# Reordering VectorE's maxima and moving transposes one slot earlier in the second attention

## The chip, the cores and the metric

One NeuronCore of a Trainium2 chip runs the whole program. Its engines work side by side, each on its own list of instructions in the order in which they were written, and are kept in step by semaphores: TensorE (PE, matmuls and the loads of their weights), VectorE (DVE), ScalarE (ACT), GpSimd (POOL) and SyncE (SP), which issues the DMAs. Results of matmuls land in PSUM, whose banks have to be emptied by DVE or ACT before they are written again. The metric is the device time of one execution in microseconds. The kernel before takes 2018.22 us, the median of three runs (2015.51 to 2018.62).

## The reference

A decoder layer on x of shape (4, 512, 512) in float32: layer norm and residual around each of four parts.

```python
x = x + attn_a(layernorm(x))   # 32 query heads of 16, 8 key/value heads, rotary embedding, causal
x = x + ffn(layernorm(x))      # 4-bit codes with row scales, rank-32 correction, silu(gate) * up, down
x = x + attn_b(layernorm(x))   # 32 heads of 16, biases on q, k, v and the output, causal
x = x + ffn(layernorm(x))

# attn_b, for each batch of 512 tokens
q, k, v = x @ Wq.T + bq, x @ Wk.T + bk, x @ Wv.T + bv
scores  = where(causal, q @ k.T / sqrt(16), -inf)      # per head
out     = (softmax(scores) @ v) @ Wo.T + bo
```

Only the part attn_b (names with `ab_` in the profile) is touched by the change. All its matmuls that carry accuracy are done with operands split into a high and a low part, and q and k are split into three bfloat16 parts.

## The kernel before

The four parts run one after the other, each as a phase with its own semaphores. Inside an attention phase everything is laid on a grid of *slots*. One batch has 16 steps s (two heads each), and each step has 5 slots i, so 80 slots per batch. In a slot, PE runs one fifth of the step's attention proper:

- `exp_scores`: one or two matmuls of transposed scores (L997), which ACT turns into probabilities (L748) and POOL cuts off at the diagonal (L626).
- `max_scores` (L959, and the mask matmul L960): the scores of the step two ahead, from which DVE takes the row maxima (`reduce_max`: L848 and L849 for k = 0 and 1, L852 for k = 2 to 5). Slots 0 to 3 have k = 0 to 3, slot 4 has k = 4 and 5. In `ab` the maxima have 2 PSUM banks, so maximum k takes the bank of k - 2, and in slot 4 maximum 5 waits for the reduction of maximum 3.
- in slot 2 the transposes of the split maxima (L982), which DVE copies out in slot 3 (`max_rows`, L861); in slot 4 of every second step the product with v (L1014).

Between them stand the *tasks* of the tables PLAN_B and HEAD_B, given as (slot, kind, batch offset, unit, token tile). X transposes a normalised token tile, P projects it to q, k and v of a unit of 8 heads (L247, 12 matmuls and one of the bias), T transposes the staged q and k (L1088, two parts: p = 0 in the task's slot, p = 1 in the next), F transposes the context of four heads (L1022), C a context tile (L1033), O is the output projection. A unit is 4 steps, 20 slots. P of the next unit stands in its slots 0, 2, 4 and 6 and T in 5, 7, 9 and 11; F stands in slot 17 and every tenth from there, so in slot 2 of every odd step.

The results of all tasks go through 3 PSUM banks, `ab_tasks`. `Timetable.names` lists the tasks in the order of the slots and, in a slot, in the order of the plan with T last; the n-th of the list has bank n mod 3, so each task waits in `Banks.take` until the task three before it in that list has been emptied. PE runs the tasks of one slot in another order: F, then X, C, P and O, then T.

What follows a P: in the next slot ACT copies the high part (L732) and v (L737), and DVE takes the remainder (`remainder`, L837, tile `ab_rest`), which frees the bank. In the second slot after it ACT makes the middle part (L762), and POOL the low part (L652, L654) and the copies of the parts for q and k (L636 to L639). When these are done (`replicated`), T may run. In the slot after T.0 DVE copies its result into the stacks (`stack_out`, L493), after T.1 ACT does. After F comes `finish` on DVE (L867, L872, tile `ab_ctx`).

The order on each engine is thus written out by a Python loop over the slots, the function `part` of each engine. For DVE it is, in each slot: max_rows (slot 3), finish, stack_out, X and C, O, remainder, then the slot's maxima (`maxima_of`), then layer norm statistics and normalising (`tokens_of`).

Of the kernel before, what the change touches and what calls it, by code (L numbers as in the profile page):

```python
# [25 lines left out]
BATCH, T, D = 4, 512, 512  # L26
# [335 lines left out]
def attention(nc, phase, name, consts, x_dram, y_dram, w_dram, kv_heads, units, plan, head,  # L362
# [4 lines left out]
    rope, biased = rope_dram is not None, bias_dram is not None  # L367
# [22 lines left out]
    with ExitStack() as ctx:  # L390
# [28 lines left out]
        region = sb("region", [P, 2 * 2 * SUB * EW], F32)  # L419
# [58 lines left out]
        def unit(s):  # L478
            return s // STEPS
# [5 lines left out]
        def heads(s, i):  # L485

            h = 2 * (s % STEPS) + i
            return h, HU + h // rep, h // rep

        def stack_out(copy, eng, where, u, t, p):  # L490
            n = min(8, NST - 8 * p)
            src = banks.read(eng, where, ("T", u, t, p)).bitcast(BF16)[0:STK, 0:n * P]
            copy(stacks[0:STK, u % 2, 8 * p:8 * p + n, t * P:(t + 1) * P],  # L493
                 src.rearrange("p (h t) -> p h t", t=P)).then_inc(banks.is_free(where, ("T", u, t, p)), 1)
# [273 lines left out]
        def _(dve):  # L768
# [87 lines left out]
            def max_rows(b, s):  # L856

                dve.wait_ge(rows_filled.sem, rows_filled.at(b, s + 1))
                src = av[MAXROW:MAXROW + 3, :].bitcast(BF16)
                h, _, _ = heads(s, 0)  # L860
                dve.tensor_copy(stacks[MAXROW:MAXROW + 3, unit(s) % 2, h:h + 2, :],  # L861
                                src.rearrange("p (h t) -> p h t", t=T)).then_inc(rows_made.sem, 1)
# [12 lines left out]
            def maxima_of(region, b, s, i):  # L875
                ahead, ks = MAXIMA_AT[i]
                if (after := following(region, b, s, ahead)) is not None:
                    for k in ks:
                        reduce_max(*after, k)

            def tokens_of(region, pos, b0):
                stats_ahead, _, norm_ahead = x_ahead(region)
                for _, bb, _, t in table.started(region, pos + stats_ahead, 0, "X"):
                    statistics(b0 + bb, t)
                for _, bb, _, t in table.started(region, pos + norm_ahead, 0, "X"):
                    normalise(b0 + bb, t)

            def part(region, where, b0):
                for pos, step in enumerate(region[0]):
                    if region is table.head:  # L890
                        if pos == FIRST_W:
                            first_weights()
                        if pos in OTHER_W:
                            other_weights(OTHER_W.index(pos))
                    if step is not None:
                        bs, s, i = step
                        b = b0 + bs
                        if i == ROWS_AT and (after := following(region, b, s, 1)) is not None:
                            max_rows(*after)
                    for _, bb, _, n in table.started(region, pos, 1, "F"):  # L900
                        finish(where, b0 + bb, n)
                    for _, u, t, p in table.turned(region, pos, 1):
                        if p == 0:
                            stack_out(dve.tensor_copy, dve, where, u, t, p)
                    for kind, bb, _, t in table.started(region, pos, 1, "X", "C"):
                        src, tok = banks.read(dve, where, (kind, 0, t, 0)), slice(t * P, (t + 1) * P)
                        if kind == "X":
                            src = src.rearrange("p (f t) -> p f t", f=KD)
                            dve.wait_ge(xhi_made.sem, xhi_made.at(b0 + bb, t + 1))
                            lo, hi = xt[:, LO, :, tok], xt[:, HI, :, tok]  # L910
                        else:
                            dve.wait_ge(chi_made.sem, chi_made.at(b0 + bb, t + 1))
                            lo, hi = ct[:, LO, t, :], ct[:, HI, t, :]
                        dve.tensor_tensor(lo, src, hi.bitcast(F32), ALU.subtract)\
                           .then_inc(banks.is_free(where, (kind, 0, t, 0)), 1)
                    for _, bb, _, t in table.started(region, pos, 1, "O"):
                        y = banks.read(dve, where, ("O", 0, t, 0))
                        dve.wait_ge(res_loaded[t % 2].sem, res_loaded[t % 2].at(b0 + bb, 16 * (t // 2 + 1)))
                        dve.tensor_tensor(res[:, t % 2, :], y, res[:, t % 2, :], ALU.add)\
                           .then_inc(banks.is_free(where, ("O", 0, t, 0)), 1)  # L920
                    for _, bb, u, t in table.started(region, pos, 1, "P"):

                        dve.wait_ge(v_hi.sem, v_hi.at(b0 + bb, u * NT + t + 1))
                        if rope:
                            rotate(where, b0 + bb, u, t)
                        else:
                            remainder(where, b0 + bb, u, t)
                    if step is not None:
                        maxima_of(region, b, s, i)
                    tokens_of(region, pos, b0)  # L930
                    if rope:
                        for _, bb, u, t in table.started(region, pos, 2, "P"):
                            remainder(where, b0 + bb, u, t)
                    if step is None:
                        if region is table.head and region[0][pos + 1] is not None:
                            for k in range(6):
                                reduce_max(0, 0, k)
                            max_rows(0, 0)
                            for k in range(FIRST):
                                reduce_max(0, 1, k)  # L940
# [635 lines left out]
def late(first, step, kind):  # L1576

    every = [first + step * i for i in range(BATCH_SLOTS // step)]
    return [(j % BATCH_SLOTS, kind, -(j // BATCH_SLOTS), 0, i) for i, j in enumerate(every)]


CONTEXT = [*late(16, 10, "F"), *late(33, 20, "C")]
# [7 lines left out]
)  # L1590
PLAN_B = timed(
    *[(20 * (u - 1) + j, "P", 0, u, t) for u in range(1, 4) for t, j in enumerate((0, 2, 4, 6))],
    *late(17, 10, "F"), *late(33, 20, "C"),
    *[(20 * (u - 1) + j, "T", 0, u, t) for u in range(1, 4) for t, j in enumerate((5, 7, 9, 11))],
    *[(j, "O", -1, 0, t) for t, j in enumerate((14, 15, 16, 17))],
    *[(j, "X", 1, 0, t) for t, j in enumerate((50, 53, 56, 59))],
    *[(60 + j, "P", 1, 0, t) for t, j in enumerate((0, 2, 4, 6))],
    *[(60 + j, "T", 1, 0, t) for t, j in enumerate((5, 7, 9, 11))],
)
HEAD_A = timed(  # L1600
    *[(3 + t, "X", 0, 0, t) for t in range(NT)],
# [73 lines left out]
```

## Time and profile before

| | us | share of the span |
|---|---|---|
| profiled execution | 2018.22 | |
| its span | 2016.2 | |
| PE busy (weight loads 1273.1) | 1760.3 | 87% |
| DVE busy | 1200.0 | 60% |
| ACT busy | 928.3 | 46% |
| POOL busy | 741.0 | 37% |

The span goes from the first to the last instruction. Busy time is the time in which an engine executes; waiting for a semaphore is not busy. Matmuls are pipelined, so the spans of two in a row overlap in the timeline, and the start of the next one tells more than the end. In a timeline row the bracket at the end has the idle time of that engine ahead of the instruction and what ended it. A row with x3 holds three instructions. The clock is the one granted to TensorE, where 1.00 is 2.4 GHz.

### The profile page before, as it was taken

The page shows a single profiled execution, that of the slowest core. Times are in us where ns is not written, and L with a number is a line of the kernel's source. Part 1 is how long each engine was busy: PE and PEld are TensorE (multiplying, and loading weights), DVE is VectorE, ACT ScalarE, POOL GpSimd, SP SyncE. Part 2 cuts the span into 40 slices and gives each one's busy share as a digit, 9 for nine tenths or more (in the row PEclk, how much of TensorE's full clock was granted, in tenths as well). Part 3 has the DMA queues.
Part 4 walks back from the last instruction along what each step waited for, and adds up shares of the span by engine and source line. Part 5 has one row for each costly group of instructions (what it writes and reads, how often), then busy time and mean ns, then how long its engine had stood idle before and what let it go on. Part 6 is the DMA issues. An engine that isn't in the chain of part 4 may idle for free. (4 is left out here: it accounts for less than half of the span.)

```text
span 2016.2 us, 35959 instructions
## 1 busy us (share of the span) xinstructions
PE 1760.3 (87%) x12624; PEld 1273.1 (63%) x12624; DVE 1200.0 (60%) x2474; ACT 928.3 (46%) x1740; POOL 741.0 (37%) x2278
## 2 busy tenths in 40 slices
PE   5988989989866999996598899889899875999997
PEld 4555656666545777784466666666667644787785
DVE  5787687786637655543455755665655635654543
ACT  3455555554524454541345544454453534544532
POOL 3455454454421221222355445554454521321311
PEclk8899999999987999998699999999999996999999
DMA  2000100100006311011200100100001006311010
GB/s 106 1 1 2 62 4 12 54 1 22 22 32 192 96 53 63 0 42 44 99 1 1 33 27 7 33 1 33 22 2 43 2 27 185 99 63 63 0 42 21
DMA packets 47033, 81.27 MB, mean 40 GB/s; under 512 B 6666, under 2 KB 18570, under 8 KB 46868
## 3 DMA queue, kind: packets, MB, share of 16 engines
q1 hardware_dynamic: 46868, 79.13, 12.3%
q8 instruction: 96, 1.57, 0.3%
q14 instruction: 69, 0.57, 0.1%
HBM read 62.34 MB, written 16.78 MB: 39 GB/s over the span
## 5 line engine op out<-in xcount | busy, mean ns | idle before, releaser
L247 PE MATMUL f_ring<-f_xt,f_codes 128*128 128x512 f32 (+1 forms) x1408 | 361.5, 399 | 6.6 <-DVEq L1395 5.5
L247 PEld LDWEIGHTS f_ring<-f_xt,f_codes 128*128 128x128 f32 (+1 forms) x1408 | 264.4, 188 | 76.3 <-DVEq L1395 6.2
L1253 POOL TENSOR_TENSOR f_ht<-f_work,f_ht 128x512 fp32r<-128x512 f32 (+1 forms) x88 | 114.5, 1305 | 473.1 <-ACT f_ht L1313 473.1
L748 ACT ACTIVATE aa_region<-aa_scores 128x512 f32<-128x512 f32 x320 | 185.1, 598 | 107.9 <-PE aa_scores L997 105.9
L748 ACT ACTIVATE ab_region<-ab_scores 128x512 f32<-128x512 f32 x320 | 184.7, 608 | 103.2 <-PE ab_scores L997 101.9
L626 POOL TENSOR_SCALAR_AFFINE_SELECT ab_region<-ab_region 128x128 f32<-128x128 f32 x512 | 137.9, 292 | 194.5 <-ACT ab_region L748 194.2
L1406 DVE TENSOR_TENSOR f_work<-f_ring,f_work 128x512 f32<-128x512 f32 (+1 forms) x176 | 120.6, 690 | 145.7 <-ACT f_work L1302 117.3
L1302 ACT ACTIVATE f_work<-f_ring,f_scales 128x512 f32<-128x512 f32 (+1 forms) x176 | 120.5, 685 | 171.5 <-PE f_ring L247 171.0
L959 PE MATMUL ab_maxima<-ab_stacks 96*128 96x128 bf16 (+3 forms) x512 | 144.6, 309 | 49.6 <-DVE ab_nmax L852 45.5
L247 PE MATMUL f_ring<-f_dcodes,f_ht 128*128 128x512 f32 (+1 forms) x704 | 176.0, 404 | 10.2 <-DVE f_down_x L1376 9.3
L626 POOL TENSOR_SCALAR_AFFINE_SELECT aa_region<-aa_region 128x128 f32<-128x128 f32 x512 | 137.8, 297 | 103.4 <-ACT aa_region L748 102.5
L852 DVE TENSOR_REDUCE aa_nmax<-aa_maxima 128x1 f32<-128x384 f32 (+1 forms) x256 | 149.9, 616 | 27.7 <-PE aa_maxima L960 26.3
L247 PEld LDWEIGHTS f_ring<-f_dcodes,f_ht 128*128 128x128 f32 (+1 forms) x704 | 133.0, 192 | 48.4 <-DVE f_down_x L1376 12.8
L852 DVE TENSOR_REDUCE ab_nmax<-ab_maxima 128x1 f32<-128x384 f32 (+1 forms) x256 | 150.4, 618 | 15.2 <-PE ab_maxima L960 14.3
L247 PE MATMUL ab_tasks<-ab_w,ab_xt 128*128 128x384 f32 x768 | 153.0, 348 | 4.7 <-DVE ab_bias L780 4.7
L959 PE MATMUL aa_maxima<-aa_stacks 96*128 96x128 bf16 (+3 forms) x512 | 141.7, 314 | 12.6 <-DVE aa_nmax L852 7.5
L247 PEld LDWEIGHTS ab_tasks<-ab_w,ab_xt 128*128 128x128 f32 x768 | 134.3, 192 | 9.6 <-issue 8.0
L837 DVE TENSOR_TENSOR ab_rest<-ab_tasks,ab_staged 128x256 f32<-128x256 f32 x64 | 27.1, 424 | 183.8 <-ACT ab_v L737 183.8
L997 PE MATMUL aa_scores<-aa_stacks 99*128 99x512 bf16 (+3 forms) x512 | 125.7, 308 | 4.4 <-DVE aa_stacks L861 2.9
L997 PE MATMUL ab_scores<-ab_stacks 99*128 99x512 bf16 (+3 forms) x512 | 123.6, 303 | 2.2 <-ACT ab_region L748 1.2
L959 PEld LDWEIGHTS ab_maxima<-ab_stacks 96*128 96x128 bf16 x512 | 49.9, 98 | 94.4 <-DVE ab_nmax L852 73.3
L960 PE MATMUL aa_maxima<-mask_qk,identb 128*128 128x128 bf16 x512 | 109.4, 226 | 0.0
(185 smaller groups left out, 3445.8 us busy)
## 6 DMA issues: line engine op xcount, KB each, us to landing
f_x<-mid SPq DMA_DIRECT2D x32, 256.0 KB, 4.1
f_raw<-mid SPq DMA_DIRECT2D x32, 256.0 KB, 4.1
f_raw<-in_gate_q SPq DMA_DIRECT2D x10, 512.0 KB, 5.9
f_raw<-in_up_q SPq DMA_DIRECT2D x10, 512.0 KB, 4.3
f_raw<-in_down_q SPq DMA_DIRECT2D x10, 512.0 KB, 3.8
aa_x<-in_x SPq DMA_DIRECT2D x16, 256.0 KB, 3.6
aa_res<-in_x SPq DMA_DIRECT2D x16, 256.0 KB, 2.8
mid<-aa_res SPq DMA_DIRECT2D x16, 256.0 KB, 2.0
```

What stands on the lines that cost most here:

```text
L247: mm = pe.matmul(out, w, x, start=start and i == 0, stop=stop and i == len(pairs) - 1)
L626: last = pool.affine_select(out=chunk[:, at:at + P], in_=chunk[:, at:at + P], compare_op=ALU.is_ge, fill=0.0, base=0, pattern=[[1, P]], ch ...
L748: act.activation(probs[:, s // 2 % 2, SUB * (s % 2) + i, :], scores[:, sbk, :], ACT.Exp, scale=0.25).then_inc(scores_freed[sbk].sem, 1)
L837: dve.tensor_tensor(split_cols(dst), split_cols(src), staged[:, t, :, SLOT_HI, :], ALU.subtract)\
L852: last = dve.tensor_reduce(nm[:, qt, h:h + 1], src[:, 0:(qt + 1) * P], AX_X, ALU.max, negate=True)
L959: pe.matmul(out, lhs, rhs, start=True, stop=False, skip_group_check=True)
L960: return pe.matmul(out[:, diag:diag + P], identb[:], mask[:], start=False, stop=True, skip_group_check=True)
L997: mm = pe.matmul(scores[:, sbk, at:at + n], st[:, hk, kb * P:(kb + 1) * P], st[:, h, kb * P:T], start=True, stop=True)
L1253: pool.tensor_tensor(ht[0:r, LO, n, :], hid[0:r, n % 2, :], ht[0:r, HI, n, :].bitcast(F32), ALU.subtract).then_inc(hid_lo.sem, 1)
L1302: act.activation(scaled[0:r, j, :], src, ACT.Identity, scale=scales[0:r, j, n:n + 1])\
L1406: dve.tensor_tensor(dst, src, scaled[0:r, j, :], ALU.add)\
```

## The change

In the phase `ab` (the branch without rotary embedding) DVE takes the slot's maxima right after max_rows, ahead of finish, stack_out, X and C, O and the remainder, and does statistics and normalising after stack_out. In PLAN_B, T moves from slots 5, 7, 9, 11 of a unit to 4, 6, 8, 10 and F from slot 17 to 16 of its series; C stays where it was (`CONTEXT` holds F from 16 on and C from 33 on). The table for the head of the phase, the phase `aa` and the feed-forward phases keep their order.

```diff
--- before.py
+++ after.py
@@ -897,11 +897,15 @@
                         b = b0 + bs
                         if i == ROWS_AT and (after := following(region, b, s, 1)) is not None:
                             max_rows(*after)
+                        if not rope:
+                            maxima_of(region, b, s, i)
                     for _, bb, _, n in table.started(region, pos, 1, "F"):
                         finish(where, b0 + bb, n)
                     for _, u, t, p in table.turned(region, pos, 1):
                         if p == 0:
                             stack_out(dve.tensor_copy, dve, where, u, t, p)
+                    if not rope:
+                        tokens_of(region, pos, b0)
                     for kind, bb, _, t in table.started(region, pos, 1, "X", "C"):
                         src, tok = banks.read(dve, where, (kind, 0, t, 0)), slice(t * P, (t + 1) * P)
                         if kind == "X":
@@ -925,10 +929,10 @@
                             rotate(where, b0 + bb, u, t)
                         else:
                             remainder(where, b0 + bb, u, t)
-                    if step is not None:
-                        maxima_of(region, b, s, i)
-                    tokens_of(region, pos, b0)
                     if rope:
+                        if step is not None:
+                            maxima_of(region, b, s, i)
+                        tokens_of(region, pos, b0)
                         for _, bb, u, t in table.started(region, pos, 2, "P"):
                             remainder(where, b0 + bb, u, t)
                     if step is None:
@@ -1590,12 +1594,12 @@
 )
 PLAN_B = timed(
     *[(20 * (u - 1) + j, "P", 0, u, t) for u in range(1, 4) for t, j in enumerate((0, 2, 4, 6))],
-    *late(17, 10, "F"), *late(33, 20, "C"),
-    *[(20 * (u - 1) + j, "T", 0, u, t) for u in range(1, 4) for t, j in enumerate((5, 7, 9, 11))],
+    *CONTEXT,
+    *[(20 * (u - 1) + j, "T", 0, u, t) for u in range(1, 4) for t, j in enumerate((4, 6, 8, 10))],
     *[(j, "O", -1, 0, t) for t, j in enumerate((14, 15, 16, 17))],
     *[(j, "X", 1, 0, t) for t, j in enumerate((50, 53, 56, 59))],
     *[(60 + j, "P", 1, 0, t) for t, j in enumerate((0, 2, 4, 6))],
-    *[(60 + j, "T", 1, 0, t) for t, j in enumerate((5, 7, 9, 11))],
+    *[(60 + j, "T", 1, 0, t) for t, j in enumerate((4, 6, 8, 10))],
 )
 HEAD_A = timed(
     *[(3 + t, "X", 0, 0, t) for t in range(NT)],
```

On DVE, in the second step of a unit in which P has run in slot 1 (L493 is a stack copy, L837 the remainder of a P, L852 a large reduction, L861 max_rows, L867 and L872 finish). Before:

```order
L493 COPY ab_stacks<-ab_tasks 96x8x128
L848 TENSOR_REDUCE ab_nmax<-ab_maxima 128x1
L849 TENSOR_REDUCE ab_nmax<-ab_maxima 128x1
L837 TENSOR_TENSOR ab_rest<-ab_tasks,ab_staged 128x256
L852 TENSOR_REDUCE ab_nmax<-ab_maxima 128x1
L861 COPY ab_stacks<-ab_av 3x1024
L867 RECIPROCAL ab_rden<-ab_tasks 128x16
L872 TENSOR_TENSOR ab_ctx<-ab_tasks,ab_rden 128x4x64
L493 COPY ab_stacks<-ab_tasks 96x8x128
L852 TENSOR_REDUCE ab_nmax<-ab_maxima 128x1 x3
```

After:

```order
L493 COPY ab_stacks<-ab_tasks 96x8x128
L837 TENSOR_TENSOR ab_rest<-ab_tasks,ab_staged 128x256
L848 TENSOR_REDUCE ab_nmax<-ab_maxima 128x1
L849 TENSOR_REDUCE ab_nmax<-ab_maxima 128x1
L852 TENSOR_REDUCE ab_nmax<-ab_maxima 128x1
L867 RECIPROCAL ab_rden<-ab_tasks 128x16
L872 TENSOR_TENSOR ab_ctx<-ab_tasks,ab_rden 128x4x64
L493 COPY ab_stacks<-ab_tasks 96x8x128
L837 TENSOR_TENSOR ab_rest<-ab_tasks,ab_staged 128x256
L861 COPY ab_stacks<-ab_av 3x1024
L852 TENSOR_REDUCE ab_nmax<-ab_maxima 128x1 x3
```

Finish, the stack copy of T1.0 and the remainder of P3 now stand between the reduction of k = 2 and max_rows; before, the remainder stood ahead of that reduction and finish and the stack copy behind max_rows. The first remainder of the piece after, P2's, stood ahead of the piece before.

On PE, the same step, from the context transpose (before L1022, now L1026) or the projection (L247) on; L1088 is now L1092, L959 and L960 are L963 and L964, L997 is L1001. Before:

```order
L247 MATMUL ab_tasks<-ab_w,ab_xt 128x384 x12
L247 MATMUL ab_tasks<-ab_bias,ab_sel 128x384
L1088 MATMUL ab_tasks<-identb,ab_staged 96x128 x8
L997 MATMUL ab_scores<-ab_stacks 128x384
L997 MATMUL ab_scores<-ab_stacks 128x128
L982 MATMUL ab_av<-identb,ab_nparts 3x128 x8
L959 MATMUL ab_maxima<-ab_stacks 128x384
L960 MATMUL ab_maxima<-mask_qk,identb 128x128
L1022 MATMUL ab_tasks<-identf,ab_avs 128x128 x4
L1088 MATMUL ab_tasks<-identb,ab_staged 96x128 x8
L997 MATMUL ab_scores<-ab_stacks 128x384
```

After:

```order
L1026 MATMUL ab_tasks<-identf,ab_avs 128x128 x4
L247 MATMUL ab_tasks<-ab_w,ab_xt 128x384 x12
L247 MATMUL ab_tasks<-ab_bias,ab_sel 128x384
L1092 MATMUL ab_tasks<-identb,ab_staged 96x128 x8
L1001 MATMUL ab_scores<-ab_stacks 128x384
L1001 MATMUL ab_scores<-ab_stacks 128x128
L986 MATMUL ab_av<-identb,ab_nparts 3x128 x8
L963 MATMUL ab_maxima<-ab_stacks 128x384
L964 MATMUL ab_maxima<-mask_qk,identb 128x128
L1092 MATMUL ab_tasks<-identb,ab_staged 96x128 x8
L1001 MATMUL ab_scores<-ab_stacks 128x384
```

The context transpose has gone from behind the third maximum to ahead of the projection, and the staged transposes stand one slot earlier: the one behind the projection is T1.0 (before T0.1), the one behind the third maximum is T1.1 (before T1.0).

## Rows read from the trace of the kernel before

**Rows 1.** Head of the page: span and instructions.
```profile
span 2016.2 us, 35959 instructions
```

**Rows 2.** Busy time by stretch: length, busy (x) PE, PEld, DVE, ACT, POOL, clock, DMA, GB/s.
```profile
1012.00:1560.00 548.00, 494.82 (x4448) 358.02 (x4448) 327.12 (x723) 267.59 (x590) 266.34 (x977) 0.99 0.06 19
1296.42:1333.49 37.07, 33.55 (x322) 23.98 (x321) 22.32 (x49) 19.55 (x45) 19.32 (x72) 1.00 0.04 13
```

**Rows 3.** Waits from 1012 to 1560, PE's and DVE's: total us, times, longest.
```profile
PE ab_maxima L959 <- DVE ab_nmax L852: 38.5, 40, 2.0
PE ab_tasks L1088 <- DVE ab_rest L837: 7.4, 12, 0.6
...
DVE ab_rest L837 <- ACT ab_v L737: 157.8, 55, 4.7
```

**Rows 4.** Timeline of PE, one unit: start, length, line, form, idle before.
```profile
1300.22 0.22 PE L960 MATMUL ab_maxima<-mask_qk,identb 128*128 128x128 bf16 x1
...
1301.60 0.39 PE L959 MATMUL ab_maxima<-ab_stacks 96*128 96x512 bf16 x1 [0.67 <-DVE ab_nmax L852]
...
1310.45 0.61 PE L1088 MATMUL ab_tasks<-identb,ab_staged 128*96 128x128 bf16 x8
...
1311.92 0.22 PE L960 MATMUL ab_maxima<-mask_qk,identb 128*128 128x128 bf16 x1
...
1313.20 0.62 PE L1088 MATMUL ab_tasks<-identb,ab_staged 128*96 128x128 bf16 x8 [0.62 <-DVE ab_rest L837]
...
1314.11 0.61 PE L1088 MATMUL ab_tasks<-identb,ab_staged 128*96 128x128 bf16 x8
...
1314.99 0.22 PE L960 MATMUL ab_maxima<-mask_qk,identb 128*128 128x128 bf16 x1
1316.11 0.39 PE L959 MATMUL ab_maxima<-ab_stacks 96*128 96x512 bf16 x1 [0.90 <-DVE ab_nmax L852]
...
1316.40 0.61 PE L1088 MATMUL ab_tasks<-identb,ab_staged 128*96 128x128 bf16 x8
...
1317.35 0.61 PE L1088 MATMUL ab_tasks<-identb,ab_staged 128*96 128x128 bf16 x8
1317.79 0.38 PE L997 MATMUL ab_scores<-ab_stacks 99*128 99x512 bf16 x1
```

**Rows 5.** Timeline of PE, the unit's last step.
```profile
1326.93 0.22 PE L960 MATMUL ab_maxima<-mask_qk,identb 128*128 128x128 bf16 x1
...
1329.74 0.39 PE L959 MATMUL ab_maxima<-ab_stacks 96*128 96x512 bf16 x1 [1.21 <-DVE ab_nmax L852]
```

**Rows 6.** Timeline of DVE in the same unit.
```profile
1312.63 0.42 DVE L837 TENSOR_TENSOR ab_rest<-ab_tasks,ab_staged 128x256 f32<-128x256 f32 x1 [3.08 <-ACT ab_v L737]
1312.97 0.55 DVE L852 TENSOR_REDUCE ab_nmax<-ab_maxima 128x1 f32<-128x384 f32 x1
1313.55 0.70 DVE L861 COPY ab_stacks<-ab_av 3x1024 bf16<-3x1024 bf16 x1
1314.28 0.26 DVE L867 RECIPROCAL ab_rden<-ab_tasks 128x16 f32<-128x16 f32 x1
...
1314.91 0.68 DVE L493 COPY ab_stacks<-ab_tasks 96x1024 bf16<-96x1024 bf16 x1
1315.51 1.77 DVE L852 TENSOR_REDUCE ab_nmax<-ab_maxima 128x1 f32<-128x384 f32 x3
...
1327.19 0.56 DVE L852 TENSOR_REDUCE ab_nmax<-ab_maxima 128x1 f32<-128x384 f32 x1 [0.71 <-PE ab_maxima L960]
```

**Rows 7.** Timeline of ScalarE in the unit's second step.
```profile
1311.09 1.01 ACT L493 COPY ab_stacks<-ab_tasks 96x1024 bf16<-96x1024 bf16 x1 [2.18 <-PE ab_tasks L1088]
...
1314.08 0.60 ACT L748 ACTIVATE ab_region<-ab_scores 128x512 f32<-128x512 f32 x1 [0.98 <-PE ab_scores L997]
```

**Rows 8.** Timeline of GpSimd in the unit's second step.
```profile
1315.05 0.43 POOL L652 TENSOR_TENSOR ab_staged<-ab_rest,ab_staged 128x128 bf16<-128x128 f32 x1 [1.25 <-ACT ab_staged L762]
...
1316.72 0.29 POOL L639 COPY ab_staged<-ab_staged 128x128 bf16<-128x128 bf16 x1
```


## The prediction

> **What bounds the kernel now.** I read the page's head first: a span of 2016.2 us [rows 1]; the execution itself took 2018.22, so 2.0 us lie around the span, and 2018.22 is also the median of the three runs shown. The edited branch is `if not rope`, and the edited table is PLAN_B: only the second attention (names `ab_`) changes, whose steady part starts at about 1012 us. So the next view is busy time by stretch. From 1012 to 1560 TensorE (PE) is busy 494.8 of 548 us, VectorE (DVE) 327, ScalarE 268, GpSimd 266, at a granted clock of 0.99 [rows 2]. PE sets the pace and has 53 us of idle time. The waits name it: 38.5 us in 40 waits are PE's `ab_maxima` matmul waiting for a DVE maximum, 7.4 us in 12 are a staged transpose waiting for `ab_rest` [rows 3]. DVE itself sits 157.8 us in front of `ab_rest`, waiting for ScalarE's copy of v, with the maxima queued behind it [rows 3]. That is what the first part of the edit goes for.
>
> The work repeats every 37.07 us in a unit of four steps (20 slots) that projects four token tiles P0 to P3 and turns them with eight transposes T0.0 to T3.1 [rows 2]. I call the steps A, B, C, D. PE waits at four places of it: the sixth maximum k5 of A (0.67 us), T1.0 in B (0.62), k5 of B (0.90), k5 of D (1.21) [rows 4, 5]. k5 takes the bank of k3; `ab_maxima` has two.
>
> **The terms, per unit.** I walk one unit on PE, DVE, ScalarE and GpSimd with the durations of the rows. Reusable handovers: matmul of a maximum to DVE's reduction 0.26 us (1326.93 to 1327.19) [rows 5, 6]; slot of one L852 reduction 0.58, of `max_rows` (L861) 0.73, of `finish` (L867 and L872) 0.63, of a DVE stack copy (L493) 0.60, reduction k3 to PE's k5 0.60 (1315.51 to 1316.11); from the start of `ab_rest` (L837) to the transpose that waits for it 0.57 (1312.63 to 1313.20) [rows 4, 6].
>
> *Step A, k5.* Before, mask matmul of k3 at 1300.22, k5 at 1301.60: 1.38 us, since the remainder of P1 stood ahead of the reduction. Now 0.26 + 0.60 = 0.86. **-0.52.** The remainder runs 0.6 later; T1.0, which needs it, is a whole step off.
>
> *Step A, last slot, and step B up to k2.* T0.0 moves into A's last slot: +0.44 (1317.35 to 1317.79) [rows 4], taken back below. In B, the context transpose F moves from slot 2 to slot 1, ahead of k2: +0.44. F takes the bank of T0.0, whose stack copy now stands behind k0 on DVE: 0.26 + 0.58 (I put the two small reductions of k0 at one large one) + 0.68 + 0.04 = 1.56 us from k0's mask matmul, and PE reaches F after 0.06 + 0.95 = 1.01 (1316.40 to 1317.35). +0.55. P3 then finds its bank free. Up to k2: **+0.91** with A's -0.52 in it.
>
> *Step B from k2 on.* Here is the turn. Before, the remainder of P3 ran on DVE ahead of k2. Now four things stand behind k2's reduction in one slot: `finish`, the stack copy of T1.0, the remainder of P3, all ready long before. DVE is idle until PE has run k2, since P3, T1.0 and eight small transposes lie ahead of it. And T1.1, which now stands right behind k2 on PE, takes P3's bank: the banks go round in threes in the order of the table, P3, F, T1.0, T1.1, so each waits for the third before it. T1.1 starts at 0.26 + 0.58 + 0.63 + 0.60 + 0.57 = 2.64 us after k2's mask matmul, where PE is ready at 0.06: a wait of 2.6. T2.0 follows 0.91 later at 3.55 (1313.20 to 1314.11), k5 0.94 after that at 4.49 (0.88 to the mask matmul of 1314.99, then 0.06), T2.1 at 4.78 (0.29, 1316.11 to 1316.40), and PE is ready for T3.0 at 5.73 (0.95). k5 doesn't wait: DVE has reduced k3 by 4.2.
>
> T3.0 is now four slots behind P3, not five, and needs GpSimd's replication of P3's tile. The chain to it: T1.1 at 2.64; ScalarE's stack copy starts 0.64 later (1310.45 to 1311.09) and takes 1.01, now ahead of the exponential of B's slot 3; from that exponential to GpSimd's first subtraction 0.97 (1314.08 to 1315.05); six GpSimd operations 1.96 (1315.05 to 1317.01) [rows 4, 7, 8]. Sum 7.22, T3.0 at 7.25, a wait of 1.5, and C's second slot starts at 7.69. Before, the same stretch took 1317.79 - 1311.92 = 5.87 [rows 4]. **+1.82.** Bounds of this term: if DVE were never late, T1.1 would start at 0.06 and the stretch would shrink by the two waits, -1.5; with both waits it is +1.8. I take the upper end because every link of it is a row, and the idle time ahead of L837 in B (3.08 us) [rows 6] shows that the three tasks can't slip ahead of k2: DVE runs what is written, and now waits for k2 there.
>
> *Step C.* It has one transpose less behind k2, but DVE still needs 0.26 + 0.58 + 0.73 + 0.60 = 2.17 from k2 to k5, and T3.1 only filled that time. Between -0.44 and 0; I take 0, since 2.17 is longer than what PE has left there.
>
> *Step D.* k2 to k5 took 2.81 (1326.93 to 1329.74) [rows 5]. Now again 0.26 + 0.58 + 0.63 + 0.73 + 0.60 = 2.80. The two edits undo each other: putting maxima ahead would have moved `finish` behind k3, but F a slot earlier puts it into slot 2, between k2 and `max_rows`. F's 0.44 now lies ahead of k2: 0 to 0.44, of which I take **+0.2**.
>
> A regular unit: 0.91 + 1.82 + 0 + 0.2 = **+2.93 us**.
>
> **The sum.** 15 units carry projections. Five are regular: 14.7. Three carry the output projections and have no wait at D's k5: 2.73 each, 8.2. In three (the next batch's first unit) the table gives T1.1 the bank of F, freed by `finish` 1.0 us earlier, while F waits 0.45 longer for P2's remainder: about 2.4 each, 7.2. Three carry the layer norm of the next batch; there DVE's statistics of a token tile now stand ahead of P3's remainder in B, where before they came later and held up the next reduction. No row above has their length, so they may cost or save about a microsecond against a regular unit: bounds 1.5 to 4, I take 2.5, 7.5. The first unit has no F in B and another order of banks: about 0. The last steps without projections: +0.2. Together **+37.8 us**, 2018.2 + 37.8 = **2056**. Nothing is added or removed on any engine, SP's queue and all DMAs keep their order, and the first attention and both feed-forward stages keep theirs, so all other time stays.
>
> **Two rules of the Trainium skill.** The waits for DVE's reductions are 38.5 us of PE's 53 idle [rows 2, 3], and the edit starts the reductions sooner. The Trainium skill (Perfetto Trace Analysis, Optimization Strategy) says to find the gaps of the busiest engine and make what they wait for start sooner; by that alone the 38.5 us are the prize and the sum is negative. Against it, the same page (same section) says that a gap that repeats can mean too few buffers. By it a new order only picks which of the few PSUM banks is late, and what I forecast is of that kind. The trace agrees with the second so far: all four waits of the unit are waits for a bank.
>
> **The rivals.** (1) *Faster.* The waits for k3's reduction go and no bank of a task takes their place: A -0.52 and B's 0.90, so -1.4 per unit, 15 times: -21 us, 1997. For it: 38.5 of 53 us idle have that name. It decides at T1.1 of B: it holds if P3's remainder is done before PE gets there, against which stand the 2.64 us above. (2) *Slower, but by half.* T1.1 waits, but GpSimd's chain ends before PE needs T3.0; 1.5 us per unit drop out over 14 units: about +17, 2035. For it: before, the replication ended at 1317.01 and T3.0's slot began only at 1317.79 [rows 4, 8]. (3) *The clock falls.* The granted clock is 0.99 over the stretch with waits of up to 2.0 us [rows 2, 3]; waits of 2.6 are new. If a tenth of the 548 us ran at the lower level, 1.2 GHz, PE's 49 us in it would double: 2056 + 49 = 2105. The Trainium skill (TensorE: Matmul & The Clock Gate, Part 1) has it that an idle stretch puts TensorE back to half its clock. (4) *No change*: what A and B lose and gain cancels, 2018.
>
> **How the numbers follow.** Forecast 0.73, (1) 0.08, (2) 0.12, (3) 0.04, (4) 0.03. Over 0.2% (4 us, about what a measurement of this kernel can tell from no change) faster 0.08, within 0.03, slower 0.89. The range is 2030 to 2070: the units with unknown parts and a term of 0.9 us either way per unit give 2043 to 2069, and it reaches down to take in rival 2.
>
> **What would show it.** In the new trace: PE's staged transpose waits some 2.6 us once per unit for DVE's `ab_rest` (or, in three units, 1.6 for `ab_ctx`), and 1.5 us for GpSimd's `ab_staged`; A's k5 wait falls from 0.67 to about 0.15; B's k5 wait is gone; D's stays at 1.2; the unit lasts 40.0 instead of 37.07. DVE's idle time ahead of `ab_rest` turns into idle time ahead of `ab_nmax`. The forecast is wrong if T1.1 doesn't wait, or if the unit keeps below 37.

## The result, and the profile after

The changed kernel takes 2066.77 us (median of 4 runs, 2063.78 to 2073.09) against 2017.56 (4 runs) of the kernel before: a ratio of 1.0249, with a 95% interval of 1.0222 to 1.0276. It is slower by 49 us. The forecast was 2056 with a range of 2030 to 2070. The profiled execution took 2070.07 us, the one before 2018.22. Head of the page after, beside [rows 1]:

```profile
span 2068.0 us, 35964 instructions
...
PE 1787.6 (86%) x12624; PEld 1293.8 (63%) x12624; DVE 1200.0 (58%) x2474; ACT 935.2 (45%) x1740; POOL 745.5 (36%) x2278
```

The span grew by 51.8 us. Busy time by stretch, the columns as in [rows 2]: the whole second attention, and three short pieces of it, one full-clock piece and the two kinds of piece in which the clock was down:

```profile
1012.00:1640.00 628.00, 552.00 (x4741) 399.86 (x4740) 347.28 (x765) 290.13 (x627) 287.17 (x1044) 0.95 0.05 16
1240.00:1244.80 4.80, 4.40 (x37) 3.81 (x37) 1.11 (x4) 2.48 (x7) 2.25 (x8) 1.00 0.01 3
1247.00:1252.20 5.20, 5.16 (x47) 3.99 (x48) 3.00 (x5) 3.12 (x5) 2.54 (x9) 0.67 0.00 0
1264.40:1268.30 3.90, 3.75 (x15) 3.14 (x16) 2.01 (x5) 0.60 (x1) 1.55 (x7) 0.56 0.00 0
```

The granted clock is 0.95 where it was 0.99 [rows 2]; in the last two pieces it is near half, so most of each ran at 1.2 GHz. PE's waits from 1012 to 1640 (total us, times, longest), to be read against [rows 3]:

```profile
PE ab_maxima L963 <- DVE ab_nmax L852: 29.2, 43, 2.1
PE ab_tasks L1092 <- DVE ab_rest L837: 26.4, 11, 3.4
PE ab_tasks L1026 <- DVE ab_stacks L493: 4.9, 11, 0.5
...
PE ab_tasks L1092 <- DVE ab_ctx L872: 3.8, 3, 1.3
PE ab_tasks L1092 <- POOL ab_staged L639: 3.1, 4, 1.0
```

The wait that the edit attacked shrank; the wait of a staged transpose for `ab_rest` grew from 7.4 us in 12 to 26.4 in 11. Step B of a regular unit on PE (start, length, line, form, idle before), to be read against [rows 4]:

```profile
1244.62 0.22 PE L964 MATMUL ab_maxima<-mask_qk,identb 128*128 128x128 bf16 x1
...
1247.04 0.70 PE L1092 MATMUL ab_tasks<-identb,ab_staged 128*96 128x128 bf16 x8 [2.20 <-DVE ab_rest L837]
...
1250.21 0.63 PE L963 MATMUL ab_maxima<-ab_stacks 96*128 96x512 bf16 x1
...
1251.78 0.61 PE L1092 MATMUL ab_tasks<-identb,ab_staged 128*96 128x128 bf16 x8
1252.22 0.38 PE L1001 MATMUL ab_scores<-ab_stacks 99*128 99x512 bf16 x1
```

The first row is k2's mask matmul, the second T1.1 with its wait of 2.20, the third k5, now without a wait, the fourth T3.0, the fifth C's second slot. The large maximum takes 0.63 here and 0.39 in [rows 4]: that is the lowered clock. DVE in the same microseconds shows what T1.1 waited for; compare [rows 6]:

```profile
1244.88 0.56 DVE L852 TENSOR_REDUCE ab_nmax<-ab_maxima 128x1 f32<-128x384 f32 x1 [3.77 <-PE ab_maxima L964]
1245.36 0.25 DVE L867 RECIPROCAL ab_rden<-ab_tasks 128x16 f32<-128x16 f32 x1
1245.64 0.42 DVE L872 TENSOR_TENSOR ab_ctx<-ab_tasks,ab_rden 128x256 f32<-128x256 f32 x1
1245.98 0.68 DVE L493 COPY ab_stacks<-ab_tasks 96x1024 bf16<-96x1024 bf16 x1
1246.58 0.41 DVE L837 TENSOR_TENSOR ab_rest<-ab_tasks,ab_staged 128x256 f32<-128x256 f32 x1
```

DVE sat 3.77 us in front of k2's reduction with three finished tasks queued behind it, among them the remainder (L837) that frees T1.1's bank. Before, the 3.08 us of idle time stood ahead of L837 itself. GpSimd's last operation of the replication for T3.0, and step D on PE (mask matmul of k2, then k5), beside [rows 5]:

```profile
1251.34 0.30 POOL L639 COPY ab_staged<-ab_staged 128x128 bf16<-128x128 bf16 x1
```
```profile
1261.74 0.22 PE L964 MATMUL ab_maxima<-mask_qk,identb 128*128 128x128 bf16 x1
...
1264.56 0.61 PE L963 MATMUL ab_maxima<-ab_stacks 96*128 96x512 bf16 x1 [1.49 <-DVE ab_nmax L852]
```

**The balance.** The places of the loss come out of one measure, used in all that follows: the time from the first transpose of `ab_nparts` of one step to that of the next. From the first of these 64 to the last it is 627.2 us before and 678.7 after, 51.5 more, which is the whole growth of the span. In a regular unit:

```
stretch          A to B   B to C   C to D   D to A       unit
before            14.5      7.8      7.2      7.6        37.1
after             15.4    9.6-9.9    7.3    7.6 or 9.1   40.0 to 41.5
```

In 8 units D to A is longer by about 1.5 us than in units of the same kind (six times 9.1 for 7.6, twice 10.4 for 8.8), because PE runs at half clock after k5. Without these 8 x 1.5 = 12 us, 39.5 remain, where the terms of the sum had made 37.8. More of the lowered clock is in the 39.5: some 5 us, in B and C, which the part on the clock below works out.

### The profile page after: what moved, and what is told of

The parts are those of the page before. It is cut to its first block and busy times, and to the rows that moved or that the text cites. A ratio compares the mean times of both kernels' runs of the same rounds, so it can differ in the third digit from the quotient of the medians.

```text
span 2068.0 us, 35964 instructions
## 1 busy us (share of the span) xinstructions
PE 1787.6 (86%) x12624; PEld 1293.8 (63%) x12624; DVE 1200.0 (58%) x2474; ACT 935.2 (45%) x1740; POOL 745.5 (36%) x2278
## 5 line engine op out<-in xcount | busy, mean ns | idle before, releaser
L247 PE MATMUL f_ring<-f_xt,f_codes 128*128 128x512 f32 (+1 forms) x1408 | 361.3, 399 | 6.6 <-DVEq L1399 5.5
L247 PEld LDWEIGHTS f_ring<-f_xt,f_codes 128*128 128x128 f32 (+1 forms) x1408 | 264.4, 188 | 76.3 <-DVEq L1399 6.2
L852 DVE TENSOR_REDUCE ab_nmax<-ab_maxima 128x1 f32<-128x384 f32 (+1 forms) x256 | 152.5, 621 | 137.7 <-PE ab_maxima L964 134.6
L247 PE MATMUL f_ring<-f_dcodes,f_ht 128*128 128x512 f32 (+1 forms) x704 | 176.0, 405 | 10.3 <-DVE f_down_x L1380 9.3
L963 PE MATMUL ab_maxima<-ab_stacks 96*128 96x128 bf16 (+3 forms) x512 | 151.6, 325 | 37.8 <-DVE ab_nmax L852 33.7
L247 PE MATMUL ab_tasks<-ab_w,ab_xt 128*128 128x384 f32 x768 | 161.9, 362 | 5.4 <-DVE ab_bias L780 4.7
L852 DVE TENSOR_REDUCE aa_nmax<-aa_maxima 128x1 f32<-128x384 f32 (+1 forms) x256 | 150.0, 617 | 26.2 <-PE aa_maxima L964 24.8
L247 PEld LDWEIGHTS f_ring<-f_dcodes,f_ht 128*128 128x128 f32 (+1 forms) x704 | 133.0, 192 | 48.6 <-DVE f_down_x L1380 12.9
L963 PE MATMUL aa_maxima<-aa_stacks 96*128 96x128 bf16 (+3 forms) x512 | 139.4, 309 | 12.6 <-DVE aa_nmax L852 7.5
L247 PEld LDWEIGHTS ab_tasks<-ab_w,ab_xt 128*128 128x128 f32 x768 | 143.5, 205 | 10.7 <-issue 8.0
L1001 PE MATMUL ab_scores<-ab_stacks 99*128 99x512 bf16 (+3 forms) x512 | 130.9, 319 | 0.7 <-ACT ab_region L748 0.5
L848 DVE TENSOR_REDUCE ab_nmax<-ab_maxima 128x1 f32<-128x128 f32 x128 | 36.8, 287 | 156.8 <-PE ab_maxima L964 155.7
L1001 PE MATMUL aa_scores<-aa_stacks 99*128 99x512 bf16 (+3 forms) x512 | 123.8, 303 | 4.4 <-DVE aa_stacks L861 2.9
L1092 PE MATMUL ab_tasks<-identb,ab_staged 128*96 128x128 bf16 x1024 | 89.0, 237 | 41.7 <-DVE ab_rest L837 29.0
L964 PE MATMUL ab_maxima<-mask_qk,identb 128*128 128x128 bf16 x512 | 112.4, 231 | 0.0
```

The source lines that it names most:

```text
L247: mm = pe.matmul(out, w, x, start=start and i == 0, stop=stop and i == len(pairs) - 1)
L848: dve.tensor_reduce(nm[:, 0, h:h + 1], src[:, 0:P], AX_X, ALU.max, negate=True)
L852: last = dve.tensor_reduce(nm[:, qt, h:h + 1], src[:, 0:(qt + 1) * P], AX_X, ALU.max, negate=True)
L963: pe.matmul(out, lhs, rhs, start=True, stop=False, skip_group_check=True)
L964: return pe.matmul(out[:, diag:diag + P], identb[:], mask[:], start=False, stop=True, skip_group_check=True)
L1001: mm = pe.matmul(scores[:, sbk, at:at + n], st[:, hk, kb * P:(kb + 1) * P], st[:, h, kb * P:T], start=True, stop=True)
```

## The experiments

Eleven kernels were run on the chip, each beside the kernel before. Medians of the kernel before were 2018.5 to 2020.1 us beside them, and ratios carry 95% intervals.

**The three parts, alone and in pairs.** The edit has three parts: the order on DVE (maxima ahead of the tasks), the transposes T a slot earlier, the context transposes F earlier (CONTEXT). First the order alone; from the changed kernel, PLAN_B is put back:

```
-    *CONTEXT,
-    ... "T", 0, u, t) ... enumerate((4, 6, 8, 10))],
+    *late(17, 10, "F"), *late(33, 20, "C"),
+    ... "T", 0, u, t) ... enumerate((5, 7, 9, 11))],
```

Expected:

> VectorE's new order with PLAN_B of the kernel before. Theory 1 (the loss is the meeting of the order with the earlier transposes, at the PSUM bank of P3, and with the earlier F, at the bank of k3): T1.0 waits about 0.9 us for P3's remainder, as before or a little longer, the waits at k5 shrink (A 0.67 to 0.15, B gone, D 1.21 to about 0.6), 2 us less per unit: about 1988 us, faster than before. Theory 2 (the new order of VectorE costs by itself, since remainders come later): 2030 or more. Theory 3 (the granted clock falls wherever waits shift): between.

Measured: 2019.3 us, 1.0001 [0.9985, 1.0016]. No change, where 31 us less had been expected (1988). "Why the order alone gives nothing" below says what became of them. Then the transposes alone and the context alone (order as before, one line of PLAN_B changed), and both lines together with the old order:

> T one slot earlier, VectorE's order and F of the kernel before. Theory 1: P3's remainder is ahead of k2, T1.1 finds its bank free, only T3.0 waits about 1 us for GpSimd: about 2013 us, within 10 of before. Theory 4 (the transposes stand too early for their data, whatever VectorE's order is): 30 us or more above before, 2045 and up.

> F one slot earlier, all else as before. Theory 1: finish runs while VectorE would wait for k2, D's k5 wait falls from 1.21 to about 0.6, F's 0.44 us move ahead of k2: about 2009 us, range 2000 to 2018. Were F's move the cost: above 2025.

> Both moves of PLAN_B, VectorE's order as before: the change without its first hunk. Theory 1: no wait for P3's remainder at T1.1 (at most 0.3 us), T3.0 waits about 1.5 us for GpSimd, D gains: about 2017 us, range 2005 to 2030. Theory 4: near the changed kernel, 2050 to 2067.

Measured: 2013.59 us, 0.9975 [0.9956, 0.9995]; 2017.49 us, 0.9994 [0.9977, 1.0011]; 2010.63 us, 0.9951 [0.9934, 0.9968]. The two edits of the table are worth 0.5% by themselves. By the balance the phase is 7.9 us shorter (619.3), and the three units with the layer norm carry it: 39.6 us each where it was 42.1 to 43.0, while a regular unit goes from 37.1 to 36.9. About 1.7 us of that is the clock, which fell in two of these three units before and in none with the edits. Last the new order with one of them each:

> The changed kernel with F back in its old slot: VectorE's new order and the earlier T. Theory 1 (T1.1 waits for P3's remainder, which stands behind k2): the wait is there, but without finish ahead of the remainder, 1.5 instead of 2.2 us; T3.0 waits for GpSimd or the clock falls in its place; D's step as in the order alone. 1.2 us per unit: about 2037 us, up to 2050 with the clock. If F's move were what costs (theory 5): about 2015.

> The changed kernel with T back in its old slots: VectorE's new order and the earlier F. Theory 1: the bank of P3 now goes to T1.0, which waits for finish and P3's remainder behind k2, about 2.0 us, but there is one transpose less ahead of it and T3.0 has a slot more: about 2027 us, range 2018 to 2040. If T's move is needed for all of the loss: 2020 or less.

Measured: 2053.29 us, 1.0172 [1.0152, 1.0192], and 2045.46 us, 1.0136 [1.0113, 1.0159]. The eight corners in one table:

```
                    old order      new order
old PLAN_B          1 (before)     1.000
T earlier           0.998          1.017
F earlier           0.999          1.014
both                0.995          1.025 (after)
```

No part costs anything alone. The loss is in the meeting of the new order with either earlier task. Both totals lie above what was expected (2037, at most 2050; 2027, at most 2040). The two waits themselves were foreseen: in most units T1.1 waits 1.1 us with the transposes (1.5 expected), and T1.0 waits 1.7 us with the context (2.0 expected). Not foreseen were a wait of a projection for `ab_rest`, 0.7 us in 15 units, with the transposes, and with the context six D to A that are longer by 1.5 to 1.9 us, and C to D of 7.9 for 7.2. Waits of PE from 1012 to 1640 in the order with the transposes:

```profile
PE ab_maxima L963 <- DVE ab_nmax L852: 26.2, 52, 1.2
PE ab_tasks L1092 <- DVE ab_rest L837: 20.3, 15, 2.4
PE ab_tasks L1092 <- POOL ab_staged L639: 11.7, 11, 1.1
PE ab_tasks L247 <- DVE ab_rest L837: 10.3, 15, 0.7
```

Here the waits for `ab_rest` and for GpSimd that the forecast named are seen at T1.1 and T3.0, up to 2.4 and 1.1 us, at a granted clock of 0.99 over these 628 us.

**Why the order alone gives nothing.** I had expected -1.4 us per unit or more, since k3's reduction comes sooner. Step D of the order alone, PE and then DVE:

```profile
1325.74 0.39 PE L963 MATMUL ab_maxima<-ab_stacks 96*128 96x512 bf16 x1 [0.59 <-DVE ab_nmax L852]
...
1326.96 0.23 PE L963 MATMUL ab_maxima<-ab_stacks 96*128 96x128 bf16 x1 [0.56 <-DVE ab_nmax L852]
```
```profile
1323.80 0.56 DVE L852 TENSOR_REDUCE ab_nmax<-ab_maxima 128x1 f32<-128x384 f32 x1 [0.71 <-PE ab_maxima L964]
1324.39 0.70 DVE L861 COPY ab_stacks<-ab_av 3x1024 bf16<-3x1024 bf16 x1
1325.12 0.56 DVE L852 TENSOR_REDUCE ab_nmax<-ab_maxima 128x1 f32<-128x384 f32 x1
1325.60 0.25 DVE L867 RECIPROCAL ab_rden<-ab_tasks 128x16 f32<-128x16 f32 x1
1325.88 0.42 DVE L872 TENSOR_TENSOR ab_ctx<-ab_tasks,ab_rden 128x256 f32<-128x256 f32 x1
1326.22 1.28 DVE L852 TENSOR_REDUCE ab_nmax<-ab_maxima 128x1 f32<-128x512 f32 x2
```

k5's wait falls from 1.21 [rows 5] to 0.59, and the next k0 waits 0.56 for k4's reduction, which `finish` (L867, L872) now holds up. DVE has the same row of work between two points at which PE meets it; moving `finish` behind k3 hands the wait to the next maximum. D to A is 7.6 us in both. In the balance A to B falls to 14.0 and B to C to 7.6, but C to D rises to 7.8, and the step after each output projection lasts 10.8 for 9.7.

**Which slot does it.** The changed kernel, with the maxima put back behind the tasks in slot 2 alone (TRANSPOSE_AT is 2):

```
-                        if not rope:
+                        if not rope and i != TRANSPOSE_AT:
                             maxima_of(region, b, s, i)
 ...
+                    if not rope and step is not None and i == TRANSPOSE_AT:
+                        maxima_of(region, b, s, i)
```

> The changed kernel, but in slot 2 of each step VectorE keeps the order of before, so that finish, the stack copy of T1.0 and P3's remainder stand ahead of k2 again; in the other four slots the maxima stay first. Theory 1: nearly the whole loss goes, T1.1 waits 0.3 us at most, D's k5 about 0.9: about 2010 us, within 8 of the plan alone. Theory 6 (the loss is spread over all slots by the later remainders and stack copies): 2045 or more.

Measured: 2019.94 us, 1.0003 [0.9988, 1.0018]. The new order in one slot of five carries 47 us, about what the whole change costs. Waits of PE, 1012 to 1640:

```profile
PE ab_maxima L965 <- DVE ab_nmax L852: 28.1, 53, 0.9
PE ab_tasks L1094 <- POOL ab_staged L639: 13.8, 12, 1.2
PE ab_tasks L1028 <- DVE ab_stacks L493: 4.9, 11, 0.5
```

The wait for `ab_rest` at T1.1 has gone from the top, B to C is 7.3, and T3.0's wait for GpSimd is there. It stays 9 us above the table edits with the old order (2010.63), so the new order in the other slots costs a little too: 0.1 to 0.7 us per unit, and 2.0 in one, where the clock fell after D's k5. F's wait for a stack copy (4.9 us in 11) is a part of it; the rest I have not settled.

**Which of the tasks in slot 2.** The changed kernel, with only P3's remainder put ahead of k2 there, `finish` and the stack copy left behind it:

```
                             max_rows(*after)
                         if not rope:
+                            if i == TRANSPOSE_AT:
+                                remainders(region, pos, where, b0)
                             maxima_of(region, b, s, i)
 ...
-                    for _, bb, u, t in table.started(region, pos, 1, "P"): ...
+                    if rope or step is None or step[2] != TRANSPOSE_AT:
+                        remainders(region, pos, where, b0)
```

> The changed kernel, but in slot 2 VectorE takes P3's remainder ahead of k2; finish and the stack copy of T1.0 stay behind k2. Theory 1 in its narrow form (the bank of P3 at T1.1 is the loss in step B): T1.1 doesn't wait, B's k5 waits 1.0 us instead, B's step falls from 9.7 to about 7.3, D's stays at 7.6 or 9.1 by the clock: about 2030 us, range 2025 to 2042. If finish and the stack copy behind k2 count as much as the remainder: 2050 or more.

Measured: 2044.3 us, 1.0125 [1.0099, 1.015]. In regular units B to C drops from 9.6 to 7.1 us, the whole loss of B from k2 on. So the remainder is what costs there, as the second term has it. The total lies just above the range expected (2025 to 2042). In the next batch's first units B to C stays at 8.5: there T1.1 takes the bank of F, and `finish` still stands behind k2 (1.3 us, three times). The units with layer norm keep most of their length too (B to D 20.0 to 21.1). A to B stays at 15.4 and D to A at 7.6 or 9.1. Waits of PE, 1012 to 1640, those for maxima and for `ab_ctx` now first:

```profile
PE ab_maxima L965 <- DVE ab_nmax L852: 43.2, 57, 2.1
PE ab_tasks L1094 <- DVE ab_ctx L872: 9.1, 14, 1.3
```

**What the clock costs.** The changed kernel, with matmuls put into the two long waits: eight ahead of T1.1, five ahead of k5 in each fourth step but the first such of a batch. They write to a bank of the scores that is free and overwritten by the next scores matmul, so nothing computed changes.

```
+            def keep_busy(b, s, i, n):
+                c = SUB * s + i + 1
+                pe.wait_ge(scores_freed[c % 2].sem, scores_freed[c % 2].at(b, c // 2))
+                ...
+                for _ in range(n):
+                    pe.matmul(scores[:, c % 2, :], st[0:STK, hk, 0:P], st[0:STK, h, :], start=True, stop=True)
 ...
+                                if not rope and k == 5 and s % 4 == 3 and s > 3:
+                                    keep_busy(b, s, i, 5)
 ...
+                        if not rope and (t, p) == (1, 1) and step is not None:
+                            keep_busy(b, s, i, 8)
```

> The changed kernel with matmuls that nobody reads put into TensorE's two long waits, 8 of 512 columns (1.7 us) ahead of T1.1 and 5 (1.1 us) ahead of D's k5, into the scores bank that is free then; their results are overwritten. If the lower granted clock after these waits costs time (theory 3, as a part): the clock goes back to 0.98 or more, T3.0 now waits about 1.5 us for GpSimd, D's step is 7.6 us throughout instead of 9.1 in eight units: about 2055 us. If the clock costs nothing because waits cover it: 2067, as the changed kernel. If the fillers outlast the waits: above 2067.

Measured: 2057.43 us, 1.0193 [1.0165, 1.0221]: 9 us faster than the changed kernel, with more work on the busiest engine, and near the 2055 expected. Its stretch, its T1.1, T3.0 and D's k5, one unit:

```profile
1012.00:1640.00 628.00, 573.69 (x4988) 404.15 (x4987) 351.31 (x776) 292.86 (x638) 289.11 (x1055) 0.99 0.05 16
...
1248.75 0.65 PE L1103 MATMUL ab_tasks<-identb,ab_staged 128*96 128x128 bf16 x8 [0.47 <-DVE ab_rest L837]
...
1253.33 0.65 PE L1103 MATMUL ab_tasks<-identb,ab_staged 128*96 128x128 bf16 x8 [1.23 <-POOL ab_staged L639]
...
1266.18 0.39 PE L963 MATMUL ab_maxima<-ab_stacks 96*128 96x512 bf16 x1 [0.41 <-DVE ab_nmax L852]
```

The granted clock is 0.99 again. D to A is 7.6 in all regular units but the first, whose k5 was given no matmuls. B to C hardly gains (9.5 for 9.6 to 9.9): with PE at full clock T3.0 arrives early and waits 1.23 us for GpSimd. In the units with layer norm the clock does cost time there. From B to D, the middle unit of three before, the last of three before, then the middle one of the changed kernel and of this one (same columns):

```profile
1268.21:1288.25 20.04, 15.32 (x166) 9.94 (x165) 17.30 (x40) 12.01 (x23) 9.08 (x33) 1.00 0.11 27
1433.49:1454.39 20.90, 16.54 (x166) 11.10 (x165) 17.30 (x40) 12.01 (x23) 9.07 (x33) 0.92 0.15 51
1285.49:1307.22 21.73, 17.11 (x159) 11.42 (x157) 17.39 (x40) 11.09 (x20) 10.06 (x33) 0.84 0.10 26
1285.64:1305.67 20.03, 16.35 (x167) 10.30 (x166) 17.40 (x40) 10.86 (x20) 10.08 (x33) 1.00 0.12 28
```

At full clock this piece lasts 20.0 us before and after. It is 0.9 longer with a clock of 0.92, 1.7 with 0.84.

**Can more be had.** The table edits with the old order, and in slot 3 alone the maxima ahead of the rows and the remainder, against the wait of D's k5:

```
+                        if not rope and i == ROWS_AT:
+                            maxima_of(region, b, s, i)
 ...
-                    if step is not None:
+                    if step is not None and (rope or i != ROWS_AT):
                         maxima_of(region, b, s, i)
```

> A version made from the findings: PLAN_B as changed, VectorE's order of before, but in slot 3 the maximum k3 ahead of max_rows and of P1's remainder. A's k5 wait falls from 0.67 to 0.15, C's 0.58 and most of D's 0.87 go, exp_scores of the next step may wait for max_rows in D: 1.1 us less per unit than the plan alone (2011): about 1996 us, range 1990 to 2008. If VectorE's chain from k2 to k4 is the bound rather than k3's place in it, nothing but A's part: 2003 to 2010.

Measured: 2010.97 us, 0.9956 [0.994, 0.9972], no better than the table edits alone and above the range expected (1990 to 2008). Waits of PE, 1012 to 1640:

```profile
PE ab_maxima L961 <- DVE ab_nmax L852: 14.4, 42, 0.9
PE ab_maxima L961 <- ACT ab_stacks L493: 10.8, 12, 0.9
PE ab_av L1016 <- DVE ab_stacks L861: 6.4, 27, 0.3
```

The waits for maxima fall to 14.4 us (38.4 in the table edits alone), but 10.8 us for ScalarE's stack copy and 6.4 of `ab_av` for the rows are new. Regular units fall from 36.9 to 36.2, and the next step after each output projection lasts 10.6 us for 9.3. The same with T3 one slot later:

> As e10, and T3 stays in its old slots 11 and 12, so that GpSimd's copies of P3's parts have a slot more. The wait of T3.0 for GpSimd (0.9 us) goes, against 0.4 us of work less in that place: 0.5 us per unit better than e10, about 1989 us, range 1982 to 2005. If something else takes up the time: as e10.

Measured: 2017.38 us, 0.9988 [0.9972, 1.0004]. It was expected at 1989, at most 2005. GpSimd's wait at T3.0 is gone, and `ab_av` waits for GpSimd's `ab_nparts` instead:

```profile
PE ab_av L984 <- POOL ab_nparts L616: 11.3, 14, 1.1
```

Of the kernels run, the table edits with the old order are the fastest, 0.5% under the kernel before.

## Why the forecast was near, and where its steps missed

**A's k5** (-0.52): held. The wait is 0.16 us after; 0.15 was forecast.

**Up to k2 of B** (+0.91): held. A to B grew from 14.5 to 15.4. F waits 0.45 us for T0.0's stack copy; the 4.9 us in 11 of `ab_stacks` L493 above are this wait.

**T1.1** (a wait of 2.6): held but for its size, 2.20. T1.1 starts 1247.04 - 1244.62 = 2.42 us after k2's mask matmul, not 2.64: the reciprocal starts 0.48 after the reduction, not 0.58, and T1.1 0.46 after L837, not 0.57. In the three units with layer norm it is 3.43: there DVE's statistics of a token tile stand ahead of the remainder; in three units it waits for `ab_ctx`, up to 1.3, where 1.6 was forecast. That this wait makes the loss of B in a regular unit is shown: B to C falls to 7.1 when the remainder alone goes ahead.

**T3.0** (a wait of 1.5 for GpSimd): the length held, the cause did not. Of the stretch from k2's mask matmul to C's second slot 7.69 us were forecast and 1252.22 - 1244.62 = 7.60 measured, but in regular units T3.0 does not wait. After the wait at T1.1 PE ran at half clock and came to T3.0 at 1251.78, just after GpSimd's end at 1251.64. GpSimd's chain was late as forecast; the slow clock filled the wait. Where the clock stays up, T3.0 does wait: 1.23 us in the kernel with the waits filled, and 0.95 in the next batch's first units of the changed kernel. Rival 2, in which GpSimd would be in time, is refuted.

**C** (0): held. C to D is 7.2 us in the kernel with the transposes alone, as before.

**D** (+0.2, and "D's stays at 1.2"): the term held, the wait did not. F now stands ahead of D's k2 and shows in C to D, 7.34 for 7.16 us, in the changed kernel and in the one with the context alone: +0.18. From k2's mask matmul to k5 it is 2.82 us, forecast 2.80, and where the clock held D to A is the 7.6 of before. But F's transpose no longer stands between k2 and k5, PE is done sooner, and the wait is 1.49 us (2.09 in three units). I walked DVE's side of this step and not PE's. The clock falls after this wait, though not always: of the twelve waits of 1.49 or 2.09 us at this k5 between 1041 and 1664 us, eight are followed by a granted clock of 0.57 to 0.65 over the next 4 us, four by 1.00. Two equal waits with different ends:

```profile
1264.56:1268.56 4.00, 4.00 (x17) 3.39 (x18) 1.85 (x4) 0.60 (x1) 1.55 (x7) 0.57 0.00 0
1664.00:1668.00 4.00, 3.24 (x29) 1.95 (x30) 2.69 (x7) 1.88 (x4) 2.29 (x10) 1.00 0.00 0
```

The eight cost 1.5 us each, 12 us. Length alone does not decide it: before, this k5 waited 1.2 us nine times and 1.48 three times, and the clock was 1.00 over the next 4 us each time. With the wait filled the clock held, so the idle time is needed for the fall; what else is needed stays open.

**The clock** (rival 3, 2105 us, chance 0.04): half right. It asked whether a tenth of the stretch would run at the lower level. A granted clock of 0.95 is a tenth of the time at half speed ((1 - 0.95) / 0.5), against a fiftieth before. What failed is the price, and that the sum left it at nothing. I had doubled all of PE's time there, 49 us. The measured price, beyond what the clock cost before, is about 17 us: 12 after D's k5; 3.2 in the three units with layer norm, which together take 4.9 us more from B to D than at full clock, where before they took 1.7 more; and 2.0 after T1.1 in the eight regular units and those with output projections (B to C of 9.6 to 9.9 for 9.5), where PE's slow time mostly lies beside GpSimd's chain. The kernel with the waits filled, at 2057.4, lies where the terms without the clock had put it, 2056, but in part by chance: its added matmuls cost 3.2 us in the first unit (39.85 for 36.63). The Trainium skill (TensorE: Matmul & The Clock Gate, Part 1) ties the half clock to how busy PE has been. The trace agrees that it comes after idle stretches, but not after each of them, as the two equal waits above show.

**The sum by kinds of unit,** first without the 12 us only, then without all 17 us of the clock:

```
kind of unit                forecast   less 12   less 17
regular                       14.7      15.2      14.0
with output projections        8.2       9.7       8.9
next batch's first units       7.2       7.6       7.6
with layer norm                7.5       5.9       2.7
first unit and tail            0.2       1.1       1.1
together                      37.8      39.5      34.3
```

The term of the layer norm was far too large. At full clock, by the rows from B to D above, its units lose 0.9 us each: what A to B loses, and nothing from B to D; 2.5 was taken, with bounds of 1.5 to 4. So the near sum is in part luck: the sum was 3.5 us too large in its terms, most of it here, and lacked 17 us of the clock. The profiled execution lies 14.0 us above the forecast, and the median 3.3 below that execution.

**The order by itself.** Rival 1 (-1.4 per unit, no bank late) is refuted in its condition, since T1.1 does wait. It is refuted in its price too: in the order alone T1.0 waits 0.63 us for P3's remainder in a regular unit, as before (0.62), and the gain was 0, as DVE's chain from k2 to the next k0 keeps its length. The rival, and my expectation of the order alone, counted A's -0.52 and B's 0.90 as gains; the measured sum for A and B in the order alone is 14.0 + 7.6 against 14.5 + 7.8, that is -0.7 in a regular unit, given back in C (+0.6) and after the output projections (+1.1 in each of three). The forecast of the whole did not feel this, because its C and D were walked with DVE's chain in full.

## What to carry to other kernels

When an engine with an ordered queue serves several producers, putting the urgent item first also puts a new wait in front of everything behind it: ask when its input comes, and which finished items then stand behind it, holding banks that the same producer needs. Edits that are each harmless can meet in one slot, so run the corners, not only the whole. And when the busiest engine's wait grows, walk that engine's side too: what stood in the wait before can have moved off, and a wait can cost clock on top of time. A sum that comes out near can hide two misses of opposite sign; split it by kind of work before trusting its terms.

## What the runs showed of the hardware

At D's k5 the kernel before waits 1.2 us nine times and 1.48 three times, and the clock stays at 1.00 over the next 4 us each time. Of the waits of 1.49 and 2.09 us in the changed kernel eight of twelve were followed by about half clock for some microseconds, and so were all eight waits of 2.20 us at T1.1. Redundant matmuls inside the waits kept the clock at 0.99 and made the kernel 9 us faster. What a lowered clock costs depends on what PE would have met next: 0.1 to 0.5 us per unit where it was about to wait for GpSimd (1.23 us at full clock), 1.5 us after D's k5, up to 1.7 us in a unit with layer norm.
